# Attention step reordered on VectorE, ScalarE and TensorE; one-hots in three operations; inverse table summed in SBUF

**Profiler page.** How to read it: one execution, slowest core, us unless ns; L and a number is a source line. 1 busy time by engine, 2 the same in 40 slices (tenths; PEclk the granted TensorE clock), 3 DMA queues, 4 the chain that set the end, 5 groups by cost and what they waited for, 6 DMA issues and landing times.

```text
span 304.0 us, 7421 instructions
## 1 busy us (share of the span) xinstructions
PE 247.0 (81%) x2051; PEld 175.3 (58%) x2052; DVE 132.3 (44%) x505; ACT 126.7 (42%) x513; POOL 116.1 (38%) x101
## 2 busy tenths in 40 slices
PE   8686989999999999672589799989899999998200
PEld 6575777878878887261346455555555555555100
DVE  0652425397787887748613233223223323323100
ACT  1543558768769668300034233233333333333000
POOL 1240000000000000000064687787777777887610
PEclk9999999999999999677589999999999999999855
DMA  7999999920010110100022533544443453455452
GB/s 270 384 415 451 455 347 248 300 69 19 19 39 2 39 36 3 36 7 29 2 75 46 97 64 60 90 79 65 73 78 63 77 89 63 72 92 71 63 91 60
DMA packets 15591, 35.23 MB, mean 116 GB/s; under 512 B 4256, under 2 KB 11424, under 8 KB 14944
## 3 DMA queue, kind: packets, MB, share of 16 engines
q0 software_dynamic: 7776, 11.10, 21.8%
q1 hardware_dynamic: 6928, 21.33, 19.6%
q10 hardware_dynamic: 864, 2.50, 2.2%
HBM read 27.51 MB, written 9.37 MB: 121 GB/s over the span
## 4 chain that ended last, share of the span: by engine, by line
PE 55%; DMA 21%; DVE 12%; issue 5%; ACT 1%; POOL 1%; SPq 1%; POOLq 0%; DVEq 0%
PE bank L1136 14%; DMA XN<-rows,IDX 13%; PE bank L957 9%; PE bank L1160 7%; PE bank L1014 5%; DMA STAGE<-wq 5%; PE bank L1002 3%; PE bank L1125 3%; PE bank L985 3%; PE bank L975 2%; DVE WORK L600 2%; PE bank L1149 2%; DVE WORK L839 1%; PE bank L901 1%; DMA out<-WORK,IDX 1%
## 5 line engine op out<-in xcount | busy, mean ns | idle before, releaser
L1136 PE MATMUL bank<-WGU,XN 128*128 x156 | 67.8, 557 | 0.0
L292 POOL TENSOR_TENSOR RSTD<-VE,MH 128x1 f32<-128x1 f32 x8 | 4.3, 542 | 112.8 <-DVE VE L619 112.8
L320 POOL DMA_INDIRECT XN<-rows,IDX x39 | 38.5, 988 | 13.5 <-issue 7.3
L1160 PE MATMUL bank<-STAGE,CA 112*128 x156 | 40.0, 379 | 0.0
L429 ACT ACTIVATE WORK<-bank,NM 128x64 f32<-128x64 f32 x128 | 38.0, 328 | 2.2 <-DVE NM L590 2.1
L1136 PEld LDWEIGHTS bank<-WGU,XN 128*128 128x128 f32 x156 | 26.4, 189 | 17.4 <-issue 14.6
L329 POOL DMA_INDIRECT out<-WORK,IDX x20 | 31.8, 1590 | 11.1 <-issue 5.3
L829 DVE TENSOR_TENSOR WORK<-WORK,bank 128x224 f32<-128x224 f32 x39 | 15.1, 387 | 45.6 <-ACT WORK L513 45.6
L1014 PE MATMUL bank<-N,WORK 128*128 128x256 f32 x128 | 33.7, 410 | 0.3 <-ACT WORK L365 0.3
L329 POOL DMA_INDIRECT odd<-WORK,IDX x19 | 30.1, 1586 | 8.5 <-issue 8.5
L957 PE MATMUL bank<-XNT,M 128*128 128x128 f32 x256 | 31.1, 275 | 2.6 <-issue 2.6
(11 more groups left out here) (134 smaller groups left out, 331.9 us busy)
## 6 DMA issues: line engine op xcount, KB each, us to landing
WGU<-wgu SPq DMA_DIRECT2D x1, 7168.0 KB, 33.8
STAGE<-wd SPq DMA_DIRECT2D x1, 3584.0 KB, 21.5
STAGE<-wq SPq DMA_DIRECT2D x4, 512.0 KB, 15.3
STAGE<-woT SPq DMA_DIRECT2D x2, 1024.0 KB, 20.4
WORK<-kcqT_a SPq DMA_DIRECT2D x2, 512.0 KB, 9.1
X<-x ACTq DMA_DIRECT2D x2, 512.0 KB, 8.8
odd<-ZERO SPq DMA_DIRECT2D x1, 1024.0 KB, 23.9
out<-X SPq DMA_DIRECT2D x8, 128.0 KB, 1.7
```

The costliest lines, as they stand in the source:

```text
L320: gp.indirect_dma_start(out=XG[:, k, :], out_offset=None, in_=rows, in_offset=bass.IndirectOffsetOnAxis(ap=rows_of, axis=0)).then_inc(gath ...
L1136: last = pe.matmul(bank[2 + j % 2][:, 0:2 * F], XGT[:, j % 2, c, :], WGU[:, bass.ds(e, 1), c, :].rearrange("p a f -> p (a f)"), start=(c = ...
L1160: last = pe.matmul(bank[6 + j % 2][:, 0:D], ACT_T[:, j % 2, c, :], WD[:, bass.ds(e, 1), c, :].rearrange("p a f -> p (a f)"), start=(c == 0 ...
```

**Old kernel.**

- median of 3 runs: 305.25 us
- profiled execution, its own time: 305.76 us
- its span: 304.0 us
- PE / DVE / ACT / POOL busy: 81% / 44% / 42% / 38%
- one attention step (78.56 to 90.35, 90.35 to 102.14, 102.14 to 113.93): 11.79 us each
- in each of these: PE / DVE / ACT busy, granted clock: 11.40 / 9.4 to 9.5 / 8.77 us, 1.00
- 113.93 to 125.03 (end of the last step): PE busy, clock: 8.50 us, 0.91
- 125.03 to 137.00 and 137.00 to 148.00 (router's tail, table): PE busy, clock: 9.37 us, 0.65 and 2.35 us, 0.64

**Task.**

```python
x = x + attention(layernorm(x), ctx)            # softmax over 64 keys, 16 heads
h = layernorm(x)
scores = softmax(h @ router_w.T + expert_bias)
top_w, top_idx = top_k(scores, 4)
top_w = top_w / top_w.sum(-1, keepdims=True)
x = x + sum_k top_w[k] * expert(top_idx[k], h)  # silu(gate) * up, then down
```

**Change tried.**

- VectorE's step runs `norm(i, 0)` ahead of `router(i - 2)`; ScalarE's step runs `top(i - 2)` after both halves of the exponentials.
- TensorE's step runs `invert(i - 3)` and `ranks(i - 2)` after the transposes and the next queries, just ahead of `attend(i)`, instead of ahead of the first transposes, and waits for the residual first.
- The router's products move to bank 7 and the counts and the inverse table to bank 6, so `route`, `ranks` and `attend` lose some of their waits for banks 4 and 5.
- The eight one-hot operations of a tile become three: two compares of 128x512 with a broadcast operand and one multiplication.
- The inverse table is no longer accumulated in a bank over all tiles: VectorE adds each tile's product to a tile in SBUF (`inverse`, one 128x128 addition per tile).

```diff
             def step(i):            # ScalarE
                 xt2(i - 2)
                 exp(i, 0)
+                exp(i, 1)
                 top(i - 2)
-                exp(i, 1)
                 pt(i, 0)
...
             def rank_rows(t, k):    # VectorE
                 if k == 0:
                     dve.wait_ge(rk, 7 * t + 7)
                     dve.wait_ge(inv_done, t + 1)
+                    dve.tensor_tensor(OHS[:, :, :], IOTAH[:, :].unsqueeze(1).to_broadcast([P, TOPK, P]),
+                                      S4F[:, :].unsqueeze(2).to_broadcast([P, TOPK, P]), ALU.is_equal).then_inc(ohs_done, 1)
+                elif k == 1:
                     dve.wait_ge(ej_done, t + 1)
-                dve.tensor_scalar(OHS[:, k, :], IOTAH[:, :], S4F[:, k:k + 1], None, ALU.is_equal).then_inc(ohs_done, 1)
-                dve.tensor_scalar(VEJ[:, k, :], IOTAH[:, :], EJ4[:, k:k + 1], TOK[:, :],
-                                  ALU.is_equal, ALU.mult).then_inc(ohs_done, 1)
+                    dve.tensor_tensor(VEJ[:, :, :], IOTAH[:, :].unsqueeze(1).to_broadcast([P, TOPK, P]),
+                                      EJ4[:, :].unsqueeze(2).to_broadcast([P, TOPK, P]), ALU.is_equal).then_inc(ohs_done, 1)
+                else:
+                    dve.wait_ge(ohs_done, 3 * t + 2)
+                    dve.tensor_scalar(VEJ[:, :, :], VEJ[:, :, :], TOK[:, :], None, ALU.mult).then_inc(ohs_done, 1)
+
+            def inverse(t):
+                if no_tile(t):
+                    return
+                dve.wait_ge(inv_done, t + 2)
+                dve.wait_ge(inv_read, t)
+                dve.tensor_tensor(INVT[:, :], bank[6][:, D:D + P], INVT[:, :], ALU.add).then_inc(inv_read, 1)
...
             def step(i, first=False):   # VectorE: rank(i - 3), maximum(i, 0), maximum(i, 1), then
+                norm(i, 0)
                 router(i - 2)
-                norm(i, 0)
                 residual(i - 1)
                 norm(i, 1)
                 norm2(i - 1)
                 weights(i - 2)
                 tally(i - 2)
+                inverse(i - 3)
...
             def attend(t):          # TensorE
                 pe.wait_ge(pt_evac, 2 * t + 2)
                 if positive(t):
                     pe.wait_ge(ctx_evac, 2 * t)
-                if positive(t - 1):
-
-                    pe.wait_ge(lg_read, t - 1)
-                    pe.wait_ge(rk_read, t - 1)
...
             def route(t):
                 pe.wait_ge(l2_done, t + 1)
-
-                pe.wait_ge(ctx_evac, latents(t + 1, 0))
...
             def step(i, first=False):   # TensorE, from the second half of project(i - 1)
                 for q in range(NP // 2, NP):
                     project(i - 1, q)
-                ranks(i - 2)
-                invert(i - 3)
                 transposed(i, 0)
                 for q in range(4):
                     query(i + 1, 0, q)
                 transposed(i, 1)
                 for q in range(4):
                     query(i + 1, 1, q)
+                if not no_tile(i - 1):
+                    pe.wait_ge(x1_done, i)
+                invert(i - 3)
+                ranks(i - 2)
                 if first:
                     pe.wait_ge(n_evac, 4)
                 attend(i)
```

More of the change, by code:

```diff
@@ L137, in build @@
         TAB = sb("TAB", [1, P], I32)
-        INVT = WORK[:, 0:P]
+        INVT = sb("INVT", [P, P])
         OHC = WORK[:, P:2 * P]
@@ L179, in build @@
         casts, mt_done, rk_done, rk = sem("casts"), sem("mt_done"), sem("rk_done"), sem("rank_step")
-        ohs_done, inv_done, tb, tab_done, tab_ready = sem("ohs_done"), sem("inv_done"), sem("table_step"), sem("tab_done"), sem("tab_ready")
+        ohs_done, inv_done, inv_read, tb, tab_done, tab_ready = sem("ohs_done"), sem("inv_done"), sem("inv_read"), sem("table_step"), sem("tab_done"), sem("tab_ready")
         slots_ready, row_stored, weight_stored = sem("slots_ready"), sem("row_stored"), sem("weight_stored")
@@ L456, in xt2 @@
                     act.wait_ge(lg_done, t)
-                evac(XN2C[:, :, :], bank[4][:, 0:D].rearrange("p (c n) -> p c n", c=IC)).then_inc(xt2_evac, 1)
+                evac(XN2C[:, :, :], bank[7][:, 0:D].rearrange("p (c n) -> p c n", c=IC)).then_inc(xt2_evac, 1)
             def top(t):
@@ L635, in router @@
                 dve.wait_ge(lg_done, t + 1)
-                dve.tensor_tensor(LG[:, :], bank[4][:, D:D + E], BI[:, :], ALU.add).then_inc(lg_read, 1)
+                if not positive(t):
+                    dve.wait_ge(ld["router"], 32)
+                dve.tensor_tensor(LG[:, :], bank[7][:, D:D + E], BI[:, :], ALU.add).then_inc(lg_read, 1)
                 wait_alone(lg_read, t + 1)
@@ L686, in tally @@
                 dve.wait_ge(rk_done, t + 1)
-                dve.tensor_tensor(RK[:, :], bank[5][:, 0:E], RUN[:, :], ALU.add).then_inc(rk, 1)
+                dve.tensor_tensor(RK[:, :], bank[6][:, D + P:D + P + E], RUN[:, :], ALU.add).then_inc(rk, 1)
                 dve.wait_ge(rk, r + 1)
-                dve.tensor_tensor(RUN[:, :], bank[5][:, E:2 * E], RUN[:, :], ALU.add).then_inc(rk_read, 1)
+                dve.tensor_tensor(RUN[:, :], bank[6][:, D + P + E:D + P + 2 * E], RUN[:, :], ALU.add).then_inc(rk_read, 1)
             def rank_split(t):
@@ L720, in rank @@
                 rank_split(t)
-                for k in range(TOPK):
+                for k in range(3):
                     rank_rows(t, k)
-                dve.wait_ge(ohs_done, 8 * t + 8)
+                dve.wait_ge(ohs_done, 3 * t + 3)
                 dve.tensor_scalar(TOK[:, :], TOK[:, :], float(P), None, ALU.add).then_inc(tok_done, 1)
@@ L744, in _ @@
             dve.memset(RUN[:, :], 0.0).then_inc(casts, 1)
+            dve.memset(INVT[:, :], 0.0).then_inc(casts, 1)
             dve.memset(SLOT[:, :, 0], 0).then_inc(casts, 1)
@@ L747, in _ @@
             dve.tensor_scalar(TOK[:, :], GCOL, 1.0, None, ALU.add).then_inc(casts, 1)
-            dve.wait_ge(casts, 7)
-            dve.wait_ge(ld["router"], 32)
+            dve.wait_ge(casts, 8)
             dve.sem_inc(inv_done, 1)
@@ L758, in _ @@
             tally(T - 2)
+            inverse(T - 3)
             norm2(T - 1)
@@ L762, in _ @@
             tally(T - 1)
+            inverse(T - 2)
             rank_split(T - 1)
@@ L780, in _ @@
             dve.tensor_reduce(CI[:, :], CUM[:, :, :], AX.X, ALU.add).then_inc(tb, 1)
-            rank_rows(T - 1, 3)
             dve.wait_ge(tb, 5)
@@ L796, in _ @@
             dve.tensor_scalar(OHC[:, :], IOTAP, EG[:, 3:4], None, ALU.is_equal).then_inc(spread, 1)
-            dve.wait_ge(inv_done, T + 1)
-            dve.tensor_copy(INVT[:, :], bank[7][:, 0:P]).then_inc(spread, 1)
+            inverse(T - 1)
             dve.wait_ge(tab_done, 1)
-            dve.tensor_copy(OHCT[:, :], bank[6][:, P:2 * P]).then_inc(spread, 1)
-            dve.tensor_copy(TAB[:, 0:P - 1], bank[6][0:1, 0:P - 1]).then_inc(tab_ready, 1)
+            dve.tensor_copy(OHCT[:, :], bank[4][:, P:2 * P]).then_inc(spread, 1)
+            dve.tensor_copy(TAB[:, 0:P - 1], bank[4][0:1, 0:P - 1]).then_inc(tab_ready, 1)
             dve.tensor_copy(TAB[:, P - 1:P], CI[0:1, E - 1:E]).then_inc(tab_ready, 1)
@@ L1013, in project @@
                         pe.wait_ge(x1_done, t)
+                    if positive(t - 1):
+                        pe.wait_ge(rk_read, t - 1)
+                    if positive(t - 2):
+                        pe.wait_ge(inv_read, t - 2)
                 m = pe.matmul(bank[6][:, 0:D], CT[:, q, :], N[:, q, :], start=(q == 0), stop=(q == NP - 1))
@@ L1016, in project @@
                     m.then_inc(out_done, 1)
-            def latents(t, b):
-                return 2 * min(t, T - 1) + b + 1 if isinstance(t, int) else 2 * t + b + 1
             def route(t):
@@ L1030, in route @@
                 for c in range(IC):
-                    last = pe.transpose(bank[4][:, c * P:(c + 1) * P], XN2[:, c * P:(c + 1) * P], IDN)
+                    last = pe.transpose(bank[7][:, c * P:(c + 1) * P], XN2[:, c * P:(c + 1) * P], IDN)
                 last.then_inc(xt2_done, 1)
@@ L1037, in logits @@
                 pe.wait_ge(xt2_evac, t + 1)
+                if not positive(t):
+                    pe.wait_ge(ld["router"], 32)
                 for c in range(IC):
-                    last = pe.matmul(bank[4][:, D:D + E], XN2C[:, c, :], RW[:, c, :], start=(c == 0), stop=(c == IC - 1))
+                    last = pe.matmul(bank[7][:, D:D + E], XN2C[:, c, :], RW[:, c, :], start=(c == 0), stop=(c == IC - 1))
                 last.then_inc(lg_done, 1)
@@ L1046, in ranks @@
                 pe.wait_ge(mt_done, t + 1)
-                pe.wait_ge(ctx_evac, latents(t + 1, 1))
                 if positive(t):
                     pe.wait_ge(rk_read, t)
-                pe.matmul(bank[5][:, 0:E], TRI[:, :], MT[:, :], start=True, stop=True)
-                pe.matmul(bank[5][:, E:2 * E], ONES[:, :], MT[:, :], start=True, stop=True).then_inc(rk_done, 1)
```

(19 more changed lines are left out.)

**Forecast.** The prediction took a 14.4 us loop through VectorE and TensorE, 2.6 us over the old step, to bound the steps: 305.25 + 13 + 0.7, less something for cheaper one-hots, gives 318.5 us, range 310 to 326.

**Outcome.** The kernel now needs 3.7% more time.

The kernel after takes 315.94 us (median of 4 runs, 314.19 to 316.88), the kernel before 304.82 us (4 runs, 302.18 to 305.75). The ratio is 1.0373, with a 95% interval of 1.0293 to 1.0452. (Medians here count every execution, while a ratio leaves out slow executions, those more than 1.5% above the fastest of the same kernel, so it can differ a little from the quotient of the medians.) The profiled execution of after took 315.99 us with a span of 314.2 us; before, 305.76 us with a span of 304.0 us.

A forecast was written before the change was run, and what follows sets the result against it.

The forecast's parts named there:

- The length of the loop: Attention steps: a loop through VectorE and TensorE takes 14.4 us, 2.6 more than the step before.
- How often it counts: The loop holds from step 2 to 3 up to 6 to 7, five times, 13 us.
- The last step's second scaling: Last attention step on VectorE: the scaling of half 1 comes some 0.7 us later.
- The one-hots: VectorE's tally: three one-hot operations cost what the eight did; the sum still took something off for cheaper ones.
- From the last scaling to the experts: The tail: about even, as the inverse additions cost there and the freed banks save.
- The clock in the steps: TensorE would idle some 3 us of 14.4; should the granted clock fall inside the steps, it gets dearer still.

**Why the prediction was right.**

**Outcome.** 318.5 us was forecast, with 310 to 326 as the range; 315.94 us was measured, against 304.82 before.

**The main cause.** The change made a loop of waits between VectorE and TensorE that is longer than either engine's work. Once ScalarE has the exponentials of half 0, VectorE scales that half of the softmax, runs the router, the residual and the scaling of half 1, which ends 7.85 us after the maxima's start; TensorE can transpose half 1 only then, makes the next queries, and only behind them the products that rank the rows; VectorE has the ranks at 10.72 us and needs 3.47 us more before the next maxima. That is 14.20 us a step where it was 11.79, with 11.5 us of work on TensorE and 9.7 on VectorE. With the ranking products alone moved into TensorE's wait ahead of the second transposes the step was 12.46 us, with the router alone put ahead of the first scaling again 12.86, and with both 12.11. With both the kernel took 304.34 us where the kernel before took 306.97 on the same chip, a ratio of 0.9897 (0.9848 to 0.9946), with all the added operations in place. So the order is the cost, and not the operations.

**The length of the loop.** The forecast put it together from one step of before: 3.2 us to the end of half 0's exponentials, 4.6 for scaling, router, residual and scaling, 2.9 on TensorE, 3.65 from tally to maxima, 14.4 in all. It measured 14.20, and nearly all of the difference lies between tally and maxima, 3.47 instead of 3.65. Adding durations along a loop works here, since each piece is a fixed run of small operations in one engine's order.

**How often it counts.** Five steps of 2.6 us were forecast, 13 us. Four steps grew by 2.41 us each and the first of the five by 1.94, 11.6 us in all. The first of them is shorter because it has no tile yet to invert: the ranks come at 10.45 us instead of 10.72, and from the tally to the maxima it takes 3.28 us instead of 3.47. The last step's second scaling was forecast 0.7 us later and is 0.62.

**The one-hots.** The forecast took three operations to cost what eight did, and still took 0.45 us off its sum for cheaper ones, which did not come. From the first one-hot to the end of the token count it was 1.82 us before (102.37 to 104.19) and is 1.86 after (95.27 to 97.13). The two compares over 512 elements take 0.69 us each, as an f32 operation of that size does, and the multiplication by a column 0.35. The Trainium skill ("VectorE: DVE Perf Modes", "What auto-detection actually checks") says that an operation with two tensor sources reaches the doubled rate only where every tensor is 16-bit with step 1 or -1, and that operations with one source can go further. By that rule, the trace agrees: the compares read an f32 column, repeated along the row, as their second tensor and ran at 0.69 us, and the multiplication, with one f16 tensor, took half of that; how much further than the doubled rate it goes, this one time doesn't show.

**What the forecast left out.** The span grew by 10.2 us and the forecast had 13.25, 3.05 more: 1.4 too much in the steps, 0.1 in the last one and 2.0 in the rest of the kernel, less the 0.45 for the one-hots. That rest is three terms that partly cancel, and the forecast named nothing for two of them.

- The start, 2.1 us shorter to the first maxima. TensorE's wait for the router's weights and bias, of which the bias landed at 28.7 us, no longer stands ahead of the first queries; they start at 26.3 instead of 28.85. Putting the wait back brought that start back to 28.81, so the wait is what held them. What it is worth in the whole kernel no run resolves: the ratio to before was 1.0358 with the wait and 1.0373 without.
- From the last scaling to the experts, called about even and 1.62 us shorter. From the last transposes to the router's sum of tile 6 it took 9.5 us before and 8.4 after. The new order of the router's transposes (136.63 us, ahead of the evictions of the attention's products, where before they stood behind one at 127.78) gave nothing of this: the output projection starts 3.2 us behind the start of those products in both traces. What is shorter ran at another clock: the last transposes (0.66 us at a clock of 1.00, before 1.11 at 0.50), and the first half of the projection with the logits (3.46 and 0.52 us, before 3.77 and 0.87). What made the other 0.5 us is open.
- The experts, 1.68 us longer. The first of these rows is of before, the second of after, each from the first gather on (columns: stretch, length, busy us and instructions of PE, PEld, DVE, ACT and POOL, granted clock, DMA share, GB/s):

```profile
151.75:154.00 2.25, 2.25 (x7) 1.58 (x5) 0.00 (x0) 0.00 (x0) 1.95 (x2) 0.54 0.17 35
160.27:164.00 3.73, 3.73 (x10) 2.33 (x9) 0.15 (x1) 0.00 (x0) 3.12 (x3) 0.50 0.26 72
```

The clock was back at 1.00 about 2 us after the first gather before, and only 8 us after it in the kernel after (at 168 us). The first four gate and up products took 3.19 us there instead of 1.67, which is 1.5 of the 1.68 us. Why the clock came back later is open: with the wait for the router's weights put back it took 8 us too, and in the three variants with a shorter step 2 to 3 us, one trace each.

**The clock in the steps.** The forecast feared that idle time would lower it. TensorE idled 2.4 to 2.7 us of each 14.20 us step, nearly all in two gaps of 1.40 and 1.27 us, and the granted clock stayed at 1.00, its upper level, 2.4 GHz. It fell in the last step, as before, where no queries are left to be made: before at 123.1 us, in the gap of 1.52 us ahead of the second transposes, and now at 134.1 us, behind those transposes, whose gap is 3.06 us.

**What stays open.** With the router first again and the ranking products in TensorE's wait the kernel is 1% faster than before, although its step is 0.32 us longer. The later wait for the bias points that way, but no run separates it, and the one trace kept of that variant can't show where the 1% comes from: its span is 304.4 us, before 304.0, and its first maxima start at 33.92 us, before 34.11, since TensorE stopped for 2.12 us in the first scores.

**What to carry to other kernels.**

When work of one engine is moved behind other work, follow who reads its result: add the durations around the whole loop, back to the same instruction a step later, and compare the sum with the busiest engine's work. If the sum is larger, the loop sets the step, however idle the engines are. A small operation belongs in a wait that exists anyway, and before it is taken out of one, look whether it was filling it.

**What the runs showed of the hardware that was not expected.**

- TensorE kept its upper clock through steps in which it was busy 81% of the time (11.5 of 14.20 us), with single gaps of 1.4 us. In the last step of before, the clock fell in the gap of 1.52 us ahead of the second transposes, with no queries in that step: four transposes took 0.44 us of the chain in the steps and 1.13 us there. The length of the gap alone doesn't tell: at the start of the kernel before, the clock stayed at 1.00 through a gap of 2.62 us ahead of the first queries, and with TensorE's wait put back in the kernel after it fell to 0.50 right behind a gap of 1.83 us at the same place.
- In three of the four traces whose queries don't wait for the router's weights TensorE stopped in the first scores for 0.43, 0.47 and 2.12 us with no semaphore to wait for, and in the fourth not at all. Each stop was behind the 25th of the 64 products and ended 2.4 us after a 16 KB load on the profile's instruction queue had started (28.5, 28.7 and 30.7 us); where that load started 2.6 us or more ahead of the same product, there was no stop. That points at instructions that came late, but no run tests it. The same instructions thus differ by up to 2 us from run to run at the start, which is more than some of the differences looked for here.
- Two moves that saved 1.74 and 1.34 us a step by themselves saved 2.09 together: each shortens the same loop until another bound, here TensorE's own order with its 11.4 us of work and a wait of 0.74 us, takes over.
